# A fused adapter, attention and Sinkhorn kernel: order of VectorE's differences and split, place of the branch stores on SyncE, and a shorter list of setup products

### What is the reference?

```python
def cond(x, A, B, ids):                       # low-rank adapter
    Bx = einsum('bni,bri->bnr', x, B[ids])
    return einsum('bnr,bor->bno', Bx, A[ids])

def attn(x, bv_q, bv_k, bv_v):                # 4 heads of 256, bind = ste_sign(bv)
    Q, K, V = xh * q_bind, xh * k_bind, xh * v_bind
    scores = einsum('bthd,bshd->bhts', Q, K) * 256 ** -0.5
    a = where(causal, sigmoid(scores * 4.0), 0.0)
    return einsum('bhts,bshd->bthd', a, V)

def ffn(x, ...):                              # 4 streams of 256
    xn = x * rsqrt(mean(x * x) + eps)
    H_res  = sinkhorn_log((xn @ W_res.T).reshape(B, T, 4, 4) + base, 50 iterations, tau=0.1)
    H_pre, H_post = softmax(xn @ W_pre.T + base), softmax(xn @ W_post.T + base)
    H_res  = (1 - g) * I + g * H_res
    y      = einsum('btnc,btn->btc', x_streams, H_pre) @ W_branch
    return einsum('btij,btjc->btic', H_res, x_streams) + einsum('btc,btn->btnc', y, H_post)

x = x + attn(cond(x, A, B, i1), bv_q, bv_k, bv_v)
x = x + ffn(cond(x, A2, B2, i2), ...)
```

### Which lines change?

On VectorE, both `minus` now come before `split(b + 1)`, and `logits(b - 1)` after it. On TensorE, `c_table` comes before `turn(0)`, `query(0)` and `score(0)`; in the slots the first half of `xb` comes before `turn2`, and `logit` after `branch`; the Gram products take four adapters at a time in place of two, 128 matmuls of 64 columns in place of 256 of 32, and the wide result is copied and stored by a matching pattern. On SyncE, x is loaded ahead of the adapters' rows, `a1t` later, `tab_m` is stored by GpSimd, and the branch stores come one round of loads later. On ScalarE, the loads of the second adapters' tables wait for x, `c_table` comes before `front_tail(0)`, and `turned2` two points later. The mask's two semaphores become one. The diff, cut to its core:

```diff
@@ -211,14 +211,14 @@
         mout = scr[:, 1024:1088]
-        lgs = scr[:, 1088:1344]
+        lgs = scr[:, 1536:2048]
         lgo = scr[:, 1344:1536]
...
-        in_con = sem("in_con"); in_ids = sem("in_ids"); in_a1 = sem("in_a1"); in_b2 = sem("in_b2", 2)
+        in_con = sem("in_con"); in_ids = sem("in_ids"); in_a1 = sem("in_a1"); in_at = sem("in_at"); in_b2 = sem("in_b2", 2)
         in_a2 = sem("in_a2"); in_w = sem("in_w"); in_bv = sem("in_bv"); in_h = sem("in_h")
@@ -235,7 +235,7 @@
         s_mm = sem("s_mm", 2); s_abs = sem("s_abs", 2); s_e = sem("s_e", 2); s_ln = sem("s_ln", 2)
-        s_min = sem("s_min", 2); s_exp = sem("s_exp", 2); p_ok = sem("p_ok", 2); p_ok2 = sem("p_ok2", 2)
+        s_min = sem("s_min", 2); s_exp = sem("s_exp", 2); p_ok = sem("p_ok", 2)
         o_mm = sem("o_mm", 2); obd_ok = sem("obd_ok", 2); oc_ok = sem("oc_ok", 2)
@@ -283,7 +283,6 @@
             sp.dma_start(a1c, io["a1c"]).then_inc(in_a1, 16)
-            sp.dma_start(a1t, io["a1t"]).then_inc(in_a1, 16)
@@ -296,27 +295,26 @@
                     sp.wait_ge(xb_mm[u], 2 * body)
+                for k in range(2):
+                    n = 4 * g + 2 * k
+                    sp.dma_start(xt[:, u, 2 * k:2 * k + 2, :],
+                                 io["x"][n:n + 2].rearrange("n p c -> p n c")
+                                 ).then_inc(x_in[2 * u + k], 16)
                 for w, tab in enumerate((io["bx"][0:NA2], io["bx"][NA1:NA1 + NA2])):
...
                                      ).then_inc(b_in[u], 16)
-                for k in range(2):
-                    n = 4 * g + 2 * k
-                    sp.dma_start(xt[:, u, 2 * k:2 * k + 2, :],
-                                 io["x"][n:n + 2].rearrange("n p c -> p n c")
-                                 ).then_inc(x_in[2 * u + k], 16)
...
             load_a(0)
+            sp.dma_start(a1t, io["a1t"]).then_inc(in_at, 16)
             for k, w in enumerate(("h_res", "h_pre", "h_post")):
...
                          ).then_inc(in_h, 16)
-            sp.wait_ge(tm_made, 1)
-            sp.dma_start(tab_m, mout).then_inc(tm_out, 16)
             load_a(1)
@@ -332,15 +330,23 @@
             sp.wait_ge(tl_ev, 5)
-            gram = tab_lg.rearrange("(i k s r) c -> k s r i c", k=4, s=2, r=R)
-            for k in range(4):
-                for s in range(2):
-                    p0 = (2 * k + s) * R
+            gram = tab_lg.rearrange("(i k s r) c -> k s r i c", k=2, s=4, r=R)
+            for k in range(2):
+                for s in range(4):
+                    p0 = (4 * k + s) * R
                     sp.dma_start(gram[k, s, :, :, 24:NLG],
-                                 lgs[p0:p0 + R, :].rearrange("p (i s c) -> p s i c", s=2, c=R)
+                                 lgs[p0:p0 + R, :].rearrange("p (i s c) -> p s i c", s=4, c=R)
                                  [:, s]).then_inc(tg_out, 16)
...
             aw = tab_t2.rearrange("i (w r j) c -> w i r (j c)", w=2, j=H)[1]
+            def store_branch(b):
+                for d in range(doubles(b), doubles(b + 1)):
+                    if d % 2 == 1:
+                        sp.wait_ge(tw_ev, d + 1)
+                        sp.dma_start(aw[4 * (d - 1):4 * (d - 1) + 8],
+                                     ws[d // 2 % 2].rearrange("p j c -> p (j c)")
+                                     ).then_inc(tw_out[d // 2 % 2], 16)
+
             for g in range(2, NGRP):
@@ -348,12 +354,11 @@
                                  ).then_inc(t2_copy, 16)
-                for d in range(doubles(g - 2), doubles(g - 1)):
-                    if d % 2 == 1:
-                        sp.wait_ge(tw_ev, d + 1)
-                        sp.dma_start(aw[4 * (d - 1):4 * (d - 1) + 8],
-                                     ws[d // 2 % 2].rearrange("p j c -> p (j c)")
-                                     ).then_inc(tw_out[d // 2 % 2], 16)
+                if g >= 3:
+                    store_branch(g - 3)
+            store_branch(NGRP - 3)
+            store_branch(NGRP - 2)
+            store_branch(NGRP - 1)
@@ -442,6 +447,7 @@
             def l_table():
+                pe.wait_ge(avt_made, 2)
                 pe.wait_ge(in_w, 32)
@@ -453,9 +459,9 @@
                     for c in range(NCH):
-                        for k in range(4):
-                            a = a2_tab[:, c * D + (4 * i + k) * 2 * R:c * D + (4 * i + k + 1) * 2 * R]
-                            mm = pe.matmul(ps[32 * k:32 * k + 32, 3, i * 2 * R:(i + 1) * 2 * R], a, a,
+                        for k in range(2):
+                            a = a2_tab[:, c * D + (2 * i + k) * 4 * R:c * D + (2 * i + k + 1) * 4 * R]
+                            mm = pe.matmul(ps[64 * k:64 * k + 64, 3, i * 4 * R:(i + 1) * 4 * R], a, a,
                                            start=(c == 0), stop=(c == NCH - 1))
@@ -493,7 +499,6 @@
                         pe.wait_ge(bind_c, 1)
-                        pe.wait_ge(avt_made, 2)
                 for c in range(NCH):
@@ -523,7 +528,7 @@
                     pe.wait_ge(s_min[1 - u], 2 * body + 2 * u)
-                if g == 1:
+                else:
                     pe.wait_ge(tc_ev, 16)
@@ -534,8 +539,7 @@
                 u, body = g % 2, g // 2
-                pe.wait_ge(p_ok[u], body + 1)
-                pe.wait_ge(p_ok2[u], body + 1)
+                pe.wait_ge(p_ok[u], 2 * body + 2)
                 pe.wait_ge(bt_ok[u], body + 1)
@@ -574,24 +578,25 @@
             xb(0, 1)
+            c_table()
             turn(0)
...
             score(0)
-            c_table()
             for b in range(NGRP):
...
                 more = f < NGRP
+                if more:
+                    xb(f, 0)
                 if b:
...
                 if more:
-                    xb(f, 0)
                     xb(f, 1)
-                if b:
-                    logit(b - 1)
-                else:
+                if b == 0:
                     l_table()
...
                     branch(doubles(b))
+                if b:
+                    logit(b - 1)
                 if more:
@@ -672,15 +677,15 @@
             act.wait_ge(in_con, 64)
-            act.wait_ge(in_a1, 32)
+            act.wait_ge(in_a1, 16)
+            act.wait_ge(x_in[0], 16)
+            act.wait_ge(x_in[1], 16)
             for half in range(2):
...
                           io["w_branch"].rearrange("(k p) c -> p k c", p=P)).then_inc(in_w, 16)
-            act.wait_ge(x_in[0], 16)
-            act.wait_ge(x_in[1], 16)
             for k in range(4):
@@ -707,7 +712,7 @@
                 act.wait_ge(tl_mm, 2)
-                act.activation(lgs, ps[:, 3, 0:256], ACT.Copy).then_inc(tl_ev, 1)
+                act.activation(lgs, ps[:, 3, :], ACT.Copy).then_inc(tl_ev, 1)
                 act.wait_ge(tl_t, 1)
@@ -840,20 +845,20 @@
-            front_tail(0)
             c_table()
             gate_exp()
+            front_tail(0)
             for b in range(NGRP):
...
                 ticks(b, 1, A_PTS)
-                if b:
-                    turned2(b - 1)
                 magnitude(b, 1)
...
                 ticks(b, 3, A_PTS)
+                if b:
+                    turned2(b - 1)
                 power(b, 1)
@@ -933,7 +938,7 @@
             dve.engine_nop().then_inc(bind_c, 1)
-            dve.wait_ge(in_a1, 32)
+            dve.wait_ge(in_a1, 16)
             for w, dst in enumerate((a1qk, a1v)):
@@ -960,6 +965,7 @@
             dve.wait_ge(vrow, 1)
+            dve.wait_ge(in_at, 16)
             for k in range(2):
@@ -1014,7 +1020,7 @@
                 dve.tensor_tensor(v, v, bc(con[:, C_CAU:C_CAU + T], 1, [P, 2 * H, T]), ALU.mult
-                                  ).then_inc(p_ok2[u], 1)
+                                  ).then_inc(p_ok[u], 1)
@@ -1202,19 +1208,17 @@
             for b in range(NGRP):
-                for n in range(4):
+                for n in range(6):
                     ticks(b, n, A_PTS)
-                if b + 1 < NGRP:
-                    split(b + 1)
-                ticks(b, 4, A_PTS)
-                if b:
-                    logits(b - 1)
-                ticks(b, 5, A_PTS)
                 minus(b, 0)
...
                 minus(b, 1)
+                if b + 1 < NGRP:
+                    split(b + 1)
                 ticks(b, 7, A_PTS)
-                if b == 0:
+                if b:
+                    logits(b - 1)
+                else:
                     gates()
@@ -1293,6 +1297,8 @@
+            pool.wait_ge(tm_made, 1)
+            pool.dma_start(tab_m, mout).then_inc(tm_out, 16)
             pool.wait_ge(idx_ok, 2)
```

### Where does the old version spend its time?

One profiled execution on the slowest core, in us unless ns is written; L12 is line 12 of the kernel. 1 busy time (PEld: TensorE's weight loads), 2 busy tenths in 40 slices (PEclk: granted clock), 3 DMA queues, 4 the chain that ended last, 5 costly groups with the idle time before them and its releaser, 6 DMA issues.

```text
span 733.7 us, 15023 instructions
## 1 busy us (share of the span) xinstructions
PE 523.4 (71%) x5260; PEld 367.1 (50%) x5260; DVE 486.9 (66%) x1218; ACT 326.0 (44%) x1120; POOL 202.7 (28%) x212
## 2 busy tenths in 40 slices
PE   4387477777667867867453394857878779989996
PEld 3266356655556645655342252434444446656553
DVE  5201022256766788888998668989989899894332
ACT  0023132435555567776676443555445545441110
POOL 0110164333322233321200352211322324435330
PEclk9989566666767677786665588675697999999998
DMA  7986636752565365563445006473678779999997
GB/s 279 364 331 225 199 92 193 261 190 105 190 224 151 124 205 186 187 207 104 162 149 224 29 31 211 158 262 141 233 255 265 266 279 340 363 385 402 405 396 288
DMA packets 92046, 166.19 MB, mean 227 GB/s; under 512 B 12405, under 2 KB 62338, under 8 KB 90882
## 3 DMA queue, kind: packets, MB, share of 16 engines
q1 hardware_dynamic: 86850, 146.70, 57.2%
q0 software_dynamic: 3840, 9.77, 4.1%
q10 hardware_dynamic: 1280, 8.75, 3.0%
HBM read 124.62 MB, written 44.76 MB: 231 GB/s over the span
## 4 chain that ended last, share of the span: by engine, by line
DVE 39%; issue 18%; PE 16%; SPq 7%; ACT 7%; DMA 7%; POOL 6%; DVEq 0%; POOLq 0%
DVE zone L1076 15%; DVE zone L1083 10%; DVE xt L1234 7%; PE ps L636 4%; PE ps L499 4%; ACT zone L778 3%; DMA cbuf<-tab_t 3%; ACT ps L782 3%; SPq L301 3%; PE ps L438 2%; PE ps L644 2%; SPq L362 2%; SPq L289 1%; DMA tab_m<-av 1%; POOL mbd L1262 1%
## 5 line engine op out<-in xcount | busy, mean ns | idle before, releaser
L778 ACT ACTIVATE zone<-zone 128x64 f32<-128x64 f32 x396 | 99.1, 250 | 195.9 <-DVE zone L1083 195.3
L636 PE MATMUL ps<-cbuf 128*64 128x256 f32 x1024 | 145.0, 428 | 52.3 <-ACT cbuf L892 26.2
L1076 DVE TENSOR_TENSOR zone<-zone,ps 128x256 f32<-128x256 f32 x346 | 137.4, 416 | 43.9 <-ACT ps L782 43.0
L1083 DVE TENSOR_REDUCE zone<-zone 128x64 f32<-128x256 f32 x388 | 149.0, 412 | 4.3
L636 PEld LDWEIGHTS ps<-cbuf 128*64 128x64 f32 x1024 | 75.9, 151 | 107.9 <-issue 60.0
L1234 DVE TENSOR_TENSOR xt<-xt,ps 128x512 f32<-128x512 f32 x128 | 85.2, 679 | 43.3 <-PE ps L644 41.8
L499 PE MATMUL ps<-xt,bt 128*32 128x128 f32 x2048 | 90.4, 356 | 14.1 <-issue 12.2
L1352 POOL TENSOR_TENSOR ubuf<-d_all,u_all 128x512 f32<-128x512 f32 x64 | 66.8, 1066 | 106.9 <-PE ps L614 83.5
L499 PEld LDWEIGHTS ps<-xt,bt 128*32 128x32 f32 x2048 | 81.4, 158 | 23.2 <-issue 18.4
L1293 POOL TENSOR_TENSOR prob<-prob,con 128x512 f32<-128x512 f32 x16 | 20.3, 1268 | 255.5 <-ACT prob L762 255.5
L782 ACT ACTIVATE ps<-zone 128x64 f32<-128x64 f32 x350 | 79.6, 228 | 10.9
(11 more groups left out here) (128 smaller groups left out, 643.9 us busy)
## 6 DMA issues: line engine op xcount, KB each, us to landing
xt<-in_x SPq DMA_DIRECT2D x32, 1024.0 KB, 7.3
xt<-in_xrow SPq DMA_DIRECT2D x32, 1024.0 KB, 7.9
out<-xt SPq DMA_DIRECT2D x32, 1024.0 KB, 6.0
bt<-in_bx SPq DMA_DIRECT2D x256, 64.0 KB
cbuf<-tab_t SPq DMA_DIRECT2D x128, 128.0 KB, 3.7
zone<-in_b2g ACTq DMA_DIRECT2D x2, 2048.0 KB, 10.1
cbuf<-in_a2c ACTq DMA_DIRECT2D x4, 1024.0 KB, 10.8
tab_t<-av SPq DMA_DIRECT2D x8, 512.0 KB
```

What stands on the lines that cost most here:

```text
L636: pe.matmul(ps[64 * q:64 * q + 64, 4 + j, h * HD:(h + 1) * HD], ut[:, u, j, n * P + 64 * q:n * P + 64 * q + 64], t2[:, u, 2 * j + q, :], s ...
L778: act.activation((lrow if row else lcol)[c], small[c], ACT.Ln).then_inc(k_ln[c], 1)
L1076: dve.tensor_tensor(t4(c), (kr if row else kc)[c] .rearrange("p (t i j) -> p t i j", i=4, j=4), bc(uv_at(c, n - 1).rearrange("p (t j) -> p ...
L1083: dve.tensor_reduce(s4(c), t4(c), AX, ALU.add).then_inc(k_sum[c], 1)
```

### How long did it take before?

| | |
|---|---|
| time, median of 3 runs | 737.65 us (735.1 to 740.68) |
| profiled execution: time, span | 735.53 us, 733.7 us |
| busy: PE, DVE, ACT, POOL | 523.4, 486.9, 326.0, 202.7 us |
| chain that ended last, by engine | DVE 39%, issue 18%, PE 16%, SPq 7%, ACT 7%, DMA 7%, POOL 6% |
| mean granted TensorE clock | 0.788 of full speed |

### Did it help?

The kernel now needs 3.4% less time.

The changed kernel takes 711.75 us (median of 4 runs, 707.79 to 716.6), the kernel before 736.38 us beside it on the same chip: ratio 0.9663, 95% interval 0.9585 to 0.974. That is 24.6 us less; 706 us had been forecast, a gain of 32. The profiled execution has a span of 710.1 us, against 733.7.

What follows compares the result with a forecast made beforehand. The prediction took setup, early attention slots and slots with VectorE full as what matters, the output phase untouched. Savings of 20 + 10 + 2 = 32 us from 737.65 gave 706 us, range 690 to 723.

Steps and rivals of the forecast that it cites:

- Setup: Before the early slots: C table's products earlier, second slot's products some 11 us sooner, halved Gram products 9 more; 20 us saved.
- The first slots: Attention slots while few Sinkhorn chains run: differences first and channel products before turn2 save 10 us, a quarter of about 40.
- The full slots: Slots in which VectorE is full: moving the branch stores and removing the split wait save 2 us together.
- The slower way: Crowded loads and SyncE's issue eat setup gains; late split costs 1 us in twelve slots: about 749 us; slower, 0.03.

### Why was the prediction right in its direction and range, and what its sum got wrong?

The forecast was 706 us with a range of 690 to 723, and the kernel took 711.75 us. The main cause of the gain, and the largest part that the profile locates, is VectorE's order. With the differences ahead of the split they no longer wait behind TensorE's channel products: the wait ahead of the split fell from 28.3 us to nothing in slots 2 to 7, ScalarE's wait for the differences from 14.9 to 0.7 us, and these slots went from 110.5 to 94.7 us. Put back to the old order while TensorE's order was old too, the kernel took 720.57 us in place of 705.49: 15.1 us for this part. Put back with TensorE's new order kept, it took 718.16 us, only 6.4 us more than the changed kernel, for TensorE's new order had already taken some of the gain away. Both orders together are worth 8.8 us by the medians (720.57 against 711.75 us). The second cause is the rest of the change, most of which acts in the setup: with both orders old the kernel still took 15.5 us less than the kernel before (736.11 us beside it), and slot 1 ended 10.6 us sooner; in the changed kernel it ended 8.1 us sooner.

Setup, forecast 20 us, measured 8.1: this is the step that failed. Its first half, what TensorE gains, came near. TensorE finished the tables 18.2 us earlier. The C table's products started at 33.3 us, where 29 had been forecast, since TensorE waited 8.55 us for the loads of the first channel products; the second slot's products started 8.2 us earlier (50.37 against 58.54 us, forecast 11), and the Gram products took 8.8 us in place of 20.2 (forecast 11). What failed was to carry TensorE's gain to the end in full. Before, SyncE had idled 9.3 us in front of the store of the logit table; after, that store waited behind a round of loads until 78.3 us, though its data were ready at about 69. The gather of the logit table waited for it, TensorE idled 6.0 us for that gather, and slot 1 took 23.4 us in place of 16.4. TensorE also idled 4.9 us for the gather of the C table; its store, though late (64.9 us, with the products done at 47.4), was not what that gather waited for, which went out behind GpSimd's mask at 71.3 us and was slow to land. With both stores put ahead of those loads and nothing else altered the kernel took 701.54 us, 10.2 less. And with the 256 small Gram products back it took 712.62 us, as good as the same: TensorE finished 12 us later, but the store of the logit table went out only 3.4 us later, since SyncE had been late by the rest. What the wider products are worth with the stores moved ahead was not measured.

Why SyncE was late is only read from the traces, not tested. ScalarE issued the 4 MB of second-adapter loads at 29.5 us before the change and at 15.2 us after it, right behind the 4 MB for the C table. The median of those four 1 MB loads then took 22.4 us to land in place of 10.8, and SyncE needed 23.85 us in place of 8.76 to issue the 16 loads of the second slot. By the Trainium skill, "DMA: Bandwidth & Descriptors", section "Issuing engines are not separate DMA queues", transfers started by different engines run on the same 16 DMA engines and interleave; the landing times of this case agree. The same section calls the time to initiate a DMA usually small relative to the DMA itself. ScalarE's 1 MB loads agree: 0.5 us each to issue, 22.4 us to land. SyncE's 64 KB loads took 1.5 us each to issue (23.85 / 16), and a round of them took longer than one of the slots 2 to 7 (94.7 / 6 = 15.8 us); how long they took to land the profile does not show.

The first slots, forecast 10 us, measured 15.8. The mechanism was right for VectorE and the size too small: of an idle time of about 40 us ahead of the split I let a quarter count; 28.3 us of idle lay in slots 2 to 7 (46.7 us lay ahead of them, where I had put 35), all of it went, and these slots became 15.8 us shorter. One part of the step had the wrong sign. Beginning the next slot's channel products before the second transpose was forecast as a help; with TensorE's old order put back (the transpose first, and the logit products ahead of the branch's) the kernel took 705.49 us, 6.3 us less. The later transpose holds ScalarE, which must copy it before it goes on to the logarithms that the differences need: ScalarE waited 11.8 us for it in slots 2 to 7, and 3.9 us with the old order. The intervals of the two ratios overlap, so the size of 6 us is less sure than its sign, which the slots' length (90.2 against 94.7 us) and the waits support. Beside VectorE's old order it did no harm: 718.16 us with it and 720.57 us without.

That the sum came within 6 us is in part luck: the setup gave 12 us less than its term, the first slots 6 us more, and inside the first slots a loss that was booked as a help stood against a larger gain.

The full slots, forecast 2 us, measured 0.1. With the branch stores alone put back the kernel took 710.39 us, and the wait for a load had been 0.6 us. VectorE is busy 166 of 193 us there, and with the split at its old place these slots took 191.6 us, so its place does not hold them back.

The slower way, in which SyncE's issue eats what the Gram products save, did happen in the setup; its other half, a late split that holds back the query in each full slot, did not: slots 8 to 15 took 193.1 us against 193.2.

### What carries over to other kernels?

When one engine's part of a serial setup is shortened, read how long the next link had idled before it. Here SyncE had idled 9.3 us, and about that much arrived (8.1 us), not the engine's own gain (18.2 us), until the in-order work queued ahead of that link was moved too. Put small stores that others wait for ahead of bulk loads that nobody needs yet. In a loop between engines, put first on each engine what the loop waits for, and check the in-order neighbours of every step that the reorder makes later: the same change here held one order that gave 15 us and one that took about 6 back, and the second did so only beside the first.

### What did the runs show of the hardware?

Issuing DMAs is not a fixed cost. The same 16 loads of 64 KB took SyncE 8.76 us before and 23.85 us after, and 23.9 to 30.7 us in the six kernels with parts of the change put back or moved; the later rounds of the setup took 9 to 12 us.

What the wider Gram products saved was gaps, not work. Each product leaves two records in the profile. Products of 32 columns came in bursts of 128 records of 1.3 to 1.9 us, parted by gaps of 4 to 5 us in which TensorE waited for nothing that the profile shows; twice as wide and half as many, they ran with one gap of 0.48 us and took 8.8 us in place of 20.2. TensorE's busy time in them did not fall (6.9 us before, 8.3 us after); the gaps fell from 13.5 to 0.5 us. With the weight loads a burst is 256 instructions. By the Trainium skill, "Runtime: NRT & Kernel Launch", section "Instruction fetch mechanics", instructions are fetched in blocks of 256 and the cost of crossing into the next one is mostly hidden. The spacing here fits such a block, and gaps of 4 to 5 us are not hidden; but the wider products, 512 instructions with their weight loads, show no such gap, and no run here tests that the gaps are the fetch.
